# Feed-forward of a token block: transposes of a later block between the two halves of the first products

### What is the reference?

```python
h = tok(x, ...)                                # position, nesting and segment embedding
h = h + attn(layernorm(h), ...)                # 8 heads of 64
h = h + ffn(layernorm(h), ...)

def ffn(x, router_w, router_b, fc1_w, fc1_b, fc2_w, fc2_b):
    logits = einsum('btd,ed->bte', x, router_w) + router_b
    topk_val, topk_idx = top_k(logits, 2)
    cw = einsum('btk,btke->bte', softmax(topk_val), one_hot(topk_idx, 8))
    h1, h2 = split(einsum('btd,efd->btef', x, fc1_w) + fc1_b, 2)     # f: 2 x 256
    y = einsum('bteh,edh->bted', silu(h1) * h2, fc2_w) + fc2_b
    return einsum('bted,bte->btd', y, cw)
```

### What does the change do?

The call that turns the rows of block n+2 moves from behind the second layer of block n-1 to the place between the two halves of block n's first products. All of its waits move with it, and nothing else changes.

```diff
@@ -1445,14 +1445,14 @@
                 pe.wait_ge(high_ready, LEAD + n + 1)
                 pe.wait_ge(gate_ready, LEAD + 2 * (n - 1))
                 fc1(i, j, 0)
+                if not last:
+                    rows_in(n + 2, i + (j + 2) // XBUFS, (j + 2) % XBUFS)
                 if not first:
                     e = pe.value_load(table_e[0:1, bass.ds(n - 1, 1)], min_val=0, max_val=EXPERTS - 1)
                 pe.wait_ge(actT_ready, LEAD + 2 * (n - 1))
                 fc1(i, j, 1)
                 if not first:
                     fc2(n - 1, (j - 1) % XBUFS, e)
-                if not last:
-                    rows_in(n + 2, i + (j + 2) // XBUFS, (j + 2) % XBUFS)
```

### What did one profiled run look like?

The page is one execution under the profiler, slowest core; times in us unless marked ns, Lnnn a source line. Parts: engine busy times, 40 slices in busy tenths (PEclk is TensorE's granted clock), DMA queues, the critical chain, the costliest instruction groups (busy, mean ns, idle before and its releaser), DMA issues. The chain is left out here.

```text
span 1257.4 us, 45913 instructions
## 1 busy us (share of the span) xinstructions
PE 1174.6 (93%) x13148; PEld 1033.4 (82%) x13149; DVE 1004.1 (80%) x3837; ACT 994.6 (79%) x3496; POOL 877.4 (70%) x1214
## 2 busy tenths in 40 slices
PE   6899999999999999999999999738999998999996
PEld 4578788888888888888888887528999998999995
DVE  6568988888888888888888887756777785777774
ACT  2799899999999999999999998735666665666663
POOL 6435877777777777777777776756777775777775
PEclk9899999999999999999999999968999998999998
DMA  5151111111111111111111111215555544554552
GB/s 177 53 193 55 47 47 40 54 50 40 50 54 40 40 56 44 42 57 45 40 60 45 40 55 48 69 54 154 148 158 151 152 136 131 146 152 142 156 157 67
DMA packets 73314, 108.31 MB, mean 86 GB/s; under 512 B 15045, under 2 KB 39333, under 8 KB 73125
## 3 DMA queue, kind: packets, MB, share of 16 engines
q1 hardware_dynamic: 53412, 62.94, 17.9%
q0 software_dynamic: 19840, 44.62, 10.2%
HBM read 45.93 MB, written 53.18 MB: 79 GB/s over the span
## 5 line engine op out<-in xcount | busy, mean ns | idle before, releaser
L773 ACT ACTIVATE probs<-ps,neg_max 128x128 f32<-128x128 f32 (+1 forms) x1024 | 337.7, 363 | 4.9 <-DVE neg_max L970 4.7
L646 POOL DMA_INDIRECT xs<-normed,row x256 | 261.7, 1022 | 81.7 <-issue 77.5
L773 ACT ACTIVATION_READ_ACCUMULATOR probs<-ps,neg_max 128x1 f32 x1024 | 236.1, 231 | 0.0
L1159 DVE SCALAR_TENSOR_TENSOR probsT<-ps,b_now,masked 128x256 f32<-128x256 f32 x288 | 126.1, 479 | 84.6 <-PE ps L1255 66.7
L1253 PE MATMUL ps<-xT_hi,w_now 128*128 128x256 f32 x576 | 174.2, 302 | 6.2 <-DVE xT_lo L1140 5.9
L729 ACT ACTIVATE masked<-ps,b_now 128x256 f32<-128x256 f32 x288 | 120.7, 471 | 65.4 <-PE ps L1255 64.4
L1255 PE MATMUL ps<-xT_hi,w_now 128*128 128x256 f32 x576 | 163.8, 284 | 0.0
L1254 PE MATMUL ps<-xT_lo,w_now 128*128 128x256 f32 x576 | 162.9, 283 | 0.0
L1436 PE MATMUL ps<-w,probsT 128*128 x1152 | 152.0, 275 | 0.0
L589 POOL TENSOR_TENSOR probs<-probs,inv_sums 128x384 f32<-128x384 f32 x120 | 99.5, 829 | 74.9 <-DVE inv_sums L919 72.6
L1381 PEld LDWEIGHTS ps<-probsT,v 128*64 128x64 f32 x2048 | 109.2, 137 | 44.9 <-issue 43.8
(11 more groups left out here) (244 smaller groups left out, 3144.1 us busy)
## 6 DMA issues: line engine op xcount, KB each, us to landing
v<-xs SPq DMA_DIRECT2D x102, 260.0 KB
kT<-xs SPq DMA_DIRECT2D x34, 260.0 KB
xs<-pad_rows SPq DMA_DIRECT2D x16, 520.0 KB, 2.9
normed<-h SPq DMA_DIRECT2D x32, 256.0 KB, 2.6
xs<-normed,row POOLq DMA_INDIRECT x256, 2.4
w_parts<-in_w SPq DMA_DIRECT2D x1, 2048.0 KB, 8.7
xs<-probs,v POOLq DMA_INDIRECT x108
out_h<-probs,v POOLq DMA_INDIRECT x108
```

What stands on the lines that cost most here:

```text
L646: pool.indirect_dma_start((xs[0], xs_parts)[k], bass.IndirectOffsetOnAxis(ap=row[par][:, k, j:j + 1].bitcast(U32), axis=0), normed2[par][: ...
L773: ins = nc.scalar.activation(probs_p[par][:, half, slots[n]], ps[:, SCORES + half, slots[n]], ACT.Exp, bias=neg_max[par][:, half, n:n + 1] ...
L1159: V.scalar_tensor_tensor(actT[z][:, f], ps[:, H2[z], f * BLK:(f + 1) * BLK], b1_now[j % WBUFS][:, 2 + f:3 + f], gate[z][:, f], ALU.add, AL ...
```

### How long did it take before?

| | before |
|---|---|
| median of three runs | 1262.01 us |
| profiled execution, its own time | 1259.53 us |
| its span | 1257.4 us |
| granted TensorE clock, mean share of full speed | 0.978 |
| PE busy | 1174.6 us (93%) |
| DVE busy | 1004.1 us (80%) |
| ACT busy | 994.6 us (79%) |
| POOL busy | 877.4 us (70%) |
| DMA | 108.31 MB, mean 86 GB/s |

### What happened to the run time?

Run time stayed within half a per cent, up by 0.21%.

| | before | after |
|---|---|---|
| median (42 runs each) | 1259.67 us | 1262.76 us |
| ratio, 95% interval | | 1.0021 [1.0013, 1.0029] |
| profiled execution, its own span | 1257.4 us | 1259.4 us |
| PE busy | 1174.6 us | 1179.3 us (94%) |
| granted clock, mean | 0.978 | 0.977 |

The kernel became slower by 0.21%, about 2.7 us: 1.0021 is the ratio of the mean times, 1262.71 to 1260.05 us, and the medians lie 3.09 us apart. The feed-forward of the traced executions is longer by 3.25 us; the part ahead of it, which the change doesn't touch, happened to be 1.24 us shorter.

The account below looks back on a forecast made before the run. TensorE, full where the change acts, was taken as the bound, so order alone gains nothing: 0 us for 142 blocks, +0.2 us between the passes, 0 at the end; 1262.0 + 0.2 = 1262.2 us, range 1259.5 to 1265.0 us.

Parts of the forecast that it names:

- steady blocks hold 2.65 us: Both passes: VectorE keeps 0.59 us idle and the multiply ends over 1 us early, so 0 us for 142 blocks.
- the new neighbours cost nothing: First products: transposes right behind them, as the pair at 1048.23 us, last 0.38 us like any other; no cost.
- a load that is now too late: Blocks: this or the broken run of first products costs 40 ns in each of 142, 5.7 us, 1267.9 us; slower 0.11.
- rows are needed 1.7 us sooner: Loads of rows: each block's rows must be in their buffer some 1.7 us sooner; no time added for it.
- The term of late rows: Steady blocks: no loss from late loads in the sum, 0 us for 142 blocks.
- The turn of the passes: Between the passes: last block's multiply 0.2 us later moves its second layer, scatters and the reload VectorE awaits: +0.2 us.
- Its first step: Last block of the first pass: multiply, ending at 1045.54 us before, comes 0.2 us later and delays its second layer.

Follow-up runs that it names:

- transposes set apart: Changed kernel with its two transposes split, one behind the first three of the first products, one behind the first six: 1261.59 us, ratio 1.0026 [1.0010, 1.0042].

### Why was the prediction right, and what it sized wrong?

**The outcome.** With the transposes of block n+2 moved between the two halves of block n's first products, the kernel took 1262.76 us in place of 1259.67 us, ratio 1.0021 [1.0013, 1.0029]. The forecast was 1262.2 us, no change beyond 0.3%, and that holds. But the forecast change was +0.2 us and the measured one is about +2.7 us; that the absolute time agrees so well is luck: the three runs of before that it started from had a median of 1262.01 us, 2.3 us above that of all 42.

**The main cause.** The largest share of the loss that the traces show is 1.41 us of 3.25 us, in four blocks whose rows landed too late for the register work behind them. TensorE's sequencer, which reads its program and issues its matmuls, has one point per block at which it waits for rows. The change put this point 1.8 us nearer to the loads (3.79 us of lead in the median before, 2.03 us after) and right ahead of the read of the expert number (`value_load`, which picks the weights of the second layer), and the second half of the first products stands behind it. In all 39 blocks of the changed kernel whose rows landed less than 1.8 us ahead, the read began 0.04 to 0.32 us behind the landing, 0.14 us in the median, so the sequencer did not get past this wait. From the landing to the first product of the second half it was 0.7 to 1.0 us in the stalled blocks. Four blocks had rows less than 0.6 us ahead, and TensorE, otherwise full, stood for 1.41 us in them. The test of this mechanism: with the read done twice the changed kernel took 1266.80 us (1.0051 [1.0029, 1.0074]), while the kernel before with two reads took 1259.43 us (1.0001 [0.9992, 1.0010]), its read starting 1.9 us before it is needed. How much of the 2.7 us of the timed runs are stalls is not shown; the 1.41 us are of the one traced execution of the changed kernel.

The Trainium skill, "Perfetto Trace Analysis", section "Sequencer Loop", says that an instruction for the engine is pushed into a queue and waits for its semaphore there, while control instructions run in the sequencer. By that rule the read would not be held by the transposes' wait; this trace does not agree, as the read starts at 1026.97 us where the rows land at 1026.93 us, with its usual lead of 1.8 us gone. The trace does not tell whether the sequencer itself waits or a queue between the waiting weight load and the read was full. The Trainium skill, "DMA: Bandwidth & Descriptors", section "Latency and other measured facts", gives a floor of about 600 ns for a `tensor_load`. The record of the read here is mostly 0.30 us long, half of that; with the register work and the range check behind it, it is 0.64 to 0.78 us from its start to the next weight load in the four stalled blocks.

**The second share.** The prediction said that steady blocks hold 2.65 us and the new neighbours cost nothing, from one pair of transposes that lasted 0.38 us like all others. A duration cannot show 8 ns, and matmul durations overlap; start to start over many blocks would have. Steady blocks went from 2.647 to 2.655 us in the mean, about 1.1 us in the two passes beside the stalls. That the order of the matmuls goes with this is shown: with the transposes put before both halves, which restores the order, a block took 2.645 us, and with the read moved ahead of the transposes, which keeps the new order, 2.655 us. The rule is not known: blocks took 2.646, 2.653, 2.659 or 2.661 us in a fixed order by buffer, transposes behind the bias product gave 2.650 us, and transposes set apart, with one break more, 2.657 us, not 2.663.

**The step that failed.** The prediction named the right rival, a load that is now too late, but gave it 40 ns in every block, 5.7 us, and put 0 us into the sum. It said that rows are needed 1.7 us sooner and set no measured lead against it; the least lead before was 1.31 us, so some blocks had to come out short. The term of late rows measured 1.41 us where 0 stood, and that of the steady blocks 1.1 us where 0 stood. The stalls are rare, since only the tail of the loads is late: 4 of 142 blocks, not all.

**The turn of the passes.** The forecast was +0.2 us there, for a multiply that comes 0.2 us later and holds back the last second layer of the first pass, and with it the scatters and the reload. Its first step holds: the last bias product of the first pass follows 1.22 us behind the one ahead of it in both kernels, though the pair of transposes (0.2 us) that stood between them is gone from there. The rest does not. The stage grew by 0.52 us, one pair of transposes more in it included, as the sum of two larger moves that the forecast had not. The stall behind fell from 5.9 to 4.8 us: the last scatter started 6.38 us behind the last bias product of the first pass before (1052.06 - 1045.68) and 5.32 us after (1051.31 - 1045.99). GpSimd, whose scatters come every 1.26 us there, was behind: counted from the first product of the feed-forward, TensorE came to that bias product 1.56 us later, the last scatter only 0.50 us later. And after the stall the clock stayed at 1.2 GHz for 6.1 us (from 1059.0 to 1065.1 us) where it had been 3.2 us: from the end of the stall to the second bias product behind it took 7.19 us in place of 5.60 us (one pair of transposes more), which took all of that back. These are single executions; over all eight traces the stage took 18.8 to 22.0 us.

**The cure that didn't pay.** With the read ahead of the transposes all stalls of the named kind went (seven blocks with rows less than 0.6 us ahead, none stalled), but the time was 1262.95 us, 1.0030 [1.0016, 1.0044]. In its trace the two passes were 0.54 us shorter than in the changed kernel, not 1.4 us: one load came so late that the transposes themselves waited 0.7 us more than usual, as there is less room between the loads and an early transposition. The turn of the passes was 1.11 us longer, for which no cause is shown.

### What carries over to other kernels?

When work that moves up in a full engine's program has a wait of its own, look at the least lead of what it waits for, not the median, and at what stands behind it in the same program: here a register read of 0.6 us behind a wait that was just met in time stalled an engine whose every operand was ready. A wait for "issue" in an engine that was full before can be its sequencer, as it was here. And to say that a new order costs nothing, measure from start to start over many blocks: 2.647 or 2.655 us is a difference that single durations hide.

### What did the runs show of the hardware that wasn't expected?

- TensorE's sequencer did not get past the semaphore wait of a weight load: in 39 blocks the register read behind it started 0.04 to 0.32 us after the landing, and the sequencer's lead over the engine, from the read to the second half of the first products, was down from 1.93 us (the median before) to as little as 0.64 us.
- The place of the float32 transposes among the first products, whose operands are of the type fp32r, went with a change of a block of 23 matmuls by 0 to 24 ns, in a sequence that repeats from turn to turn of the loop: 2.646 to 2.661 us with the transposes between the halves, 2.648 to 2.671 us with them set apart, 2.647 us with them behind the second layer. What sets it stays open.
